# A first tile of 96 tokens in each layer, and a new order of the steps on four engines

### What does this kernel compute?

```python
x = x + _layernorm(_L0_attn_ref(_layernorm(x), ...))
...
for i in range(DEPTH):                                   # DEPTH 6, WINDOW 32
    x = attn_layer(shift_tokens(x), Wqkv[i], q_scale[i], k_scale[i], Wo[i]) + x
    x = ffn_layer(shift_tokens(x), ln_g[i], ln_b[i], W1[i], b1[i], W2[i], b2[i]) + x
...
def attn_layer(x, Wqkv, qs, ksc, Wo):                    # 16 heads of 64
    q, k, v = ...; q = l2norm(q) * qs; k = l2norm(k) * ksc
    q = q * cos * scale + rotate_half(q) * sin * scale
    k = k * cos * inv + rotate_half(k) * sin * inv       # inv = 1 / scale
    out = local_attention(q, k, v)                       # each window of 32 sees itself and the one before
    return out @ Wo
def ffn_layer(x, g, bln, W1, b1, W2, b2):
    xn = layernorm(x) * g + bln
    a, gate = jnp.split(xn @ W1 + b1, 2, -1)             # 341 each
    return a * gelu(gate) @ W2 + b2
```

### What was edited?

In each layer the first tile computes queries only from its 33rd token on (`first_query`), and from the second layer on also keys only from there (`first_key`); its first 32 tokens are a margin that holds masked keys or tokens computed before. The frames of the even cores move 32 tokens to the left, and the two halves are joined accordingly. Unit by unit, the steps of a first tile then work on 96 columns in place of 128, and its mixing product and copy of window 0 fall away. The lists of the engines are put in another order: GpSimd does scale 0 ahead of all additions of the pass, and the additions 0, 1 and 2 between the other steps; VectorE takes the first probability sum and inverse ahead of x1, and the second turn (flip 1) to the start of the next pass; ScalarE and TensorE have small moves. Cut to its core:

```diff
             self.eng.wait_ge(sem, value)
 
 TENSOR_STEPS = [
-    ("vo", 3, 2), ("vo", 0, 1), ("down", 0, 3), ("project", 0, 0), ("mix", 0, 2), ("mix", 2, 2), ("nback", 0, 1),
-    ("mix", 1, 2), ("mix", 3, 2), ("spread", 0, 1), ("project", 1, 0), ("score", 0, 1), ("score", 1, 1),
-    ("out", 0, 2), ("project", 2, 0), ("mean", 0, 2), ("vo", 1, 1), ("var", 0, 2), ("project", 3, 0), ("rows", 0, 2),
-    ("xturn", 0, 1), ("vo", 2, 1), ("hid", 0, 2), ("sums", 0, 0), ("refill", 0, 0), ("nturn", 0, 0),
+    ("vo", 3, 2), ("down", 0, 3), ("project", 0, 0), ("mix", 0, 2), ("mix", 2, 2), ("nback", 0, 1), ("mix", 1, 2),
+    ("mix", 3, 2), ("spread", 0, 1), ("project", 1, 0), ("score", 0, 1), ("score", 1, 1), ("out", 0, 2),
+    ("project", 2, 0), ("mean", 0, 2), ("vo", 1, 1), ("var", 0, 2), ("project", 3, 0), ("rows", 0, 2),
+    ("xturn", 0, 1), ("vo", 2, 1), ("hid", 0, 2), ("sums", 0, 0), ("refill", 0, 0), ("nturn", 0, 0), ("vo", 0, 0),
 ]
 VECTOR_STEPS = [
-    ("new", 0, 4), ("split", 0, 2), ("split", 1, 2), ("split", 2, 2), ("split", 3, 2), ("sine", 0, 1),
+    ("flip", 1, 3), ("new", 0, 4), ("split", 0, 2), ("split", 1, 2), ("split", 2, 2), ("split", 3, 2), ("sine", 0, 1),
     ("cosine", 0, 1), ("keyed", 0, 2), ("sine", 1, 1), ("cosine", 1, 1), ("max", 0, 2), ("lower", 0, 2),
-    ("max", 1, 2), ("lower", 1, 2), ("x1", 0, 3), ("psum", 0, 2), ("sine", 2, 1), ("cosine", 2, 1), ("veps", 0, 3),
-    ("psum", 1, 2), ("inverse", 1, 2), ("inverse", 0, 2), ("gain", 0, 3), ("sine", 3, 1), ("cosine", 3, 1),
-    ("flip", 0, 2), ("flip", 1, 2), ("gated", 0, 3), ("floor", 0, 1), ("gated", 1, 3), ("gated", 2, 3),
+    ("max", 1, 2), ("lower", 1, 2), ("psum", 0, 2), ("inverse", 0, 2), ("x1", 0, 3), ("sine", 2, 1), ("cosine", 2, 1),
+    ("veps", 0, 3), ("psum", 1, 2), ("gain", 0, 3), ("sine", 3, 1), ("cosine", 3, 1), ("flip", 0, 2),
+    ("inverse", 1, 2), ("gated", 0, 3), ("floor", 0, 1), ("gated", 1, 3), ("gated", 2, 3),
 ]
 SCALAR_STEPS = [
-    ("zcopy", 1, 2), ("zcopy", 3, 2), ("square", 0, 0), ("square", 1, 0), ("exp", 0, 1), ("xsq", 0, 2),
-    ("center", 0, 2), ("exp", 1, 1), ("vocopy", 1, 1), ("square", 2, 0), ("bias", 0, 2), ("vocopy", 2, 1),
-    ("xcopy", 0, 1), ("square", 3, 0), ("gelu", 0, 2), ("nevac", 0, 0), ("gelu", 2, 2), ("gelu", 1, 2),
-    ("move", 0, 1), ("move", 1, 1), ("vocopy", 3, 1), ("vocopy", 0, 0), ("zcopy", 0, 1), ("zcopy", 2, 1),
-    ("nrows", 0, 0),
+    ("zcopy", 3, 2), ("square", 0, 0), ("square", 1, 0), ("exp", 0, 1), ("xsq", 0, 2), ("center", 0, 2),
+    ("exp", 1, 1), ("vocopy", 1, 1), ("square", 2, 0), ("bias", 0, 2), ("xcopy", 0, 1), ("square", 3, 0),
+    ("vocopy", 2, 1), ("gelu", 0, 2), ("nevac", 0, 0), ("gelu", 2, 2), ("gelu", 1, 2), ("move", 0, 1), ("move", 1, 1),
+    ("vocopy", 3, 1), ("vocopy", 0, 0), ("zcopy", 0, 1), ("zcopy", 2, 1), ("nrows", 0, 0), ("zcopy", 1, 1),
 ]
 GPSIMD_STEPS = [
-    ("nroot", 1, 1), ("add", 3, 1), ("add", 1, 0), ("scale", 0, 1), ("scale", 1, 1), ("power", 0, 2), ("pnorm", 0, 1),
-    ("add", 0, 0), ("pnorm", 1, 1), ("add", 2, 0), ("nroot", 0, 0),
+    ("scale", 0, 1), ("add", 0, 0), ("scale", 1, 1), ("power", 0, 2), ("pnorm", 0, 1), ("add", 1, 0), ("add", 2, 0),
+    ("pnorm", 1, 1), ("nroot", 0, 0), ("nroot", 1, 0), ("add", 3, 0),
 ]
 SYNC_STEPS = [
-    ("swap", 1, 4), ("swap", 2, 4), ("swap", 3, 4), ("swap", 0, 3),
+    ("swap", 1, 5), ("swap", 2, 5), ("swap", 3, 5), ("swap", 0, 4),
 ]
 
 def unrolled(steps):
 
     passes = range(UNITS + max(lag for _, _, lag in steps))
-    return [(kind, n, i - lag) for i in passes for kind, n, lag in steps if 0 <= i - lag < UNITS]
+    steps_of = [(kind, n, i - lag) for i in passes for kind, n, lag in steps if 0 <= i - lag < UNITS]
+    return [(kind, n, u) for kind, n, u in steps_of if kind not in ("mix", "zcopy") or WIN * n >= first_query(u)]
 
 
 def layer_tile(u):
     return u // TT, u % TT
+
+
+def first_key(u):
+    layer, tile = layer_tile(u)
+    return WIN if tile == 0 and layer else 0
+
+
+def first_query(u):
+    return WIN if layer_tile(u)[1] == 0 else 0
 
 
...
+                    tile, lo = u % TT, first_key(u)
                     which, half = n // 2, slice(4 * (n % 2), 4 * (n % 2) + 4)
                     if which == 0:
-                        dst = k_hat[:, half, WIN + P * tile:WIN + P * (tile + 1)]
+                        dst = k_hat[:, half, WIN + P * tile + lo:WIN + P * (tile + 1)]
                     else:
-                        dst = q_hat[:, u % 2, half, :]
+                        dst = q_hat[:, u % 2, half, lo:]
                     pool.wait_ge(scored.sem, scored.all(u - 2, range(2)))
                     pool.wait_ge(rotated.sem, rotated.at(u, n))
                     pool.wait_ge(swapped[n], 32 * (u + 1))
-                    nc.gpsimd.tensor_tensor(dst, t12[:, n, 0, :].rearrange("p (c n) -> p c n", n=P),
-                                            t2[:, n, :].rearrange("p (c n) -> p c n", n=P), ALU.add).then_inc(added.sem, 1)
+                    nc.gpsimd.tensor_tensor(dst, t12[:, n, 0, :].rearrange("p (c n) -> p c n", n=P)[:, :, lo:],
+                                            t2[:, n, :].rearrange("p (c n) -> p c n", n=P)[:, :, lo:], ALU.add).then_inc(added.sem, 1)
...
-                    nc.vector.tensor_tensor(t12[:, n, part, :].rearrange("p (c n) -> p c n", n=P), ps_r[use_of("r", ("project", n, u))[0] % 2].rearrange("p (c n) -> p c n", n=P),
-                                            rot_l[:, layer % 2, n // 2, part, cols].unsqueeze(1).to_broadcast([P, 4, P]), ALU.mult).then_inc(signal.sem, 1)
+                    nc.vector.tensor_tensor(t12[:, n, part, :].rearrange("p (c n) -> p c n", n=P)[:, :, key:],
+                                            ps_r[use_of("r", ("project", n, u))[0] % 2].rearrange("p (c n) -> p c n", n=P)[:, :, key:],
+                                            rot_l[:, layer % 2, n // 2, part, P * tile + key:P * (tile + 1)].unsqueeze(1).to_broadcast([P, 4, P - key]), ALU.mult).then_inc(signal.sem, 1)
...
-                    k = k_hat[:, :, WIN + P * tile:WIN + P * (tile + 1)]
-                    nc.vector.tensor_tensor(k, k, ps_s.rearrange("p a (c n) -> p (a c) n", n=P), ALU.mult).then_inc(keyed.sem, 1)
+                    k = k_hat[:, :, WIN + P * tile + key:WIN + P * (tile + 1)]
+                    nc.vector.tensor_tensor(k, k, ps_s.rearrange("p a (c n) -> p (a c) n", n=P)[:, :, key:], ALU.mult).then_inc(keyed.sem, 1)
...
-                        ins = nc.tensor.matmul(ps_r[at % 2][:, P * j:P * (j + 1)], w_qk_sb[:, layer % 2, 4 * n + j, :], xs[:, WIN + P * tile:WIN + P * (tile + 1)], start=True, stop=True)
+                        ins = nc.tensor.matmul(ps_r[at % 2][:, P * j + key:P * (j + 1)], w_qk_sb[:, layer % 2, 4 * n + j, :], xs[:, WIN + P * tile + key:WIN + P * (tile + 1)], start=True, stop=True)
...
-                    for w in range(4):
+                    windows = range(lo // WIN, 4)
+                    for w in windows:
                         one = slice(64 * n + WIN * (w % 2), 64 * n + WIN * (w % 2 + 1))
-                        mask = band_bf[rows, 0 if tile == 0 and w == 0 else 1, :]
+                        mask = band_bf[rows, (2 if layer == 0 else 0) if lo == WIN * w and lo else 1, :]
...
-                        for w in range(4):
+                        for w in windows:
...
-                    if n == 0:
+                    if n == (2 if lo else 0):
...
-                        ins = nc.tensor.matmul(ps_out, vo[:, layer % 2, h, :], z[:, u % 2, h, :], start=(h == 0), stop=(h == HEADS - 1))
+                        ins = nc.tensor.matmul(ps_out[:, lo:], vo[:, layer % 2, h, :], z[:, u % 2, h, lo:], start=(h == 0), stop=(h == HEADS - 1))
...
-    frame = np.arange(SEQ) + (PREFIX if core % 2 else 0)
+    frame = np.maximum(np.arange(SEQ) + (PREFIX if core % 2 else -WIN), 0)
...
-    return np.stack([np.concatenate([halves[2 * b][:CUT], halves[2 * b + 1][CUT - PREFIX:]], 0) for b in range(BATCH)])
+    return np.stack([np.concatenate([halves[2 * b][WIN:WIN + CUT], halves[2 * b + 1][CUT - PREFIX:]], 0) for b in range(BATCH)])
```

More of the change, by code:

```diff
@@ L41 @@
 CUT = 344
-assert PREFIX + DEPTH * REACH <= CUT <= SEQ
+assert PREFIX + DEPTH * REACH <= CUT <= SEQ - WIN and PREFIX + WIN + (DEPTH - 1) * REACH <= CUT
 LN_EPS = 1e-5
@@ L440, in _ @@
             nc.gpsimd.memset(xs[:, 0:WIN + 1], 0.0).then_inc(set_up, 1)
-            nc.gpsimd.memset(x1s[:, 0:1], 0.0).then_inc(set_up, 1)
+            nc.gpsimd.memset(x1s[:, 0:WIN + 1], 0.0).then_inc(set_up, 1)
             nc.gpsimd.memset(k_hat[:, :, 0:WIN], 0.0).then_inc(set_up, 1)
             nc.gpsimd.memset(pt_away[:, :], 0.0).then_inc(set_up, 1)
+            nc.gpsimd.memset(xsq[:, 0:WIN], 0.0).then_inc(set_up, 1)
             pool.wait_ge(consts_in, 16 * CONSTS)
@@ L551, in step @@
                 layer, tile = layer_tile(u)
-                cols = slice(P * tile, P * (tile + 1))
+                lo = first_query(u)
                 if kind == "square":
@@ L672, in _ @@
```

(32 more changed lines are left out.)

42 lines of the change are left out of this document (22 added, 20 removed).

### What does the profiler show before the change?

One profiled execution on the slowest core, in us unless ns is written; L12 is line 12 of the kernel. 1 busy time (PEld: TensorE's weight loads), 2 busy tenths in 40 slices (PEclk: granted clock), 3 DMA queues, 4 the chain that ended last, 5 costly groups with the idle time before them and its releaser, 6 DMA issues.

```text
span 600.6 us, 13782 instructions; the slowest of 8 cores (590.1 to 600.6 us)
## 1 busy us (share of the span) xinstructions
PE 473.2 (79%) x5639; PEld 348.6 (58%) x5639; DVE 355.3 (59%) x811; ACT 294.1 (49%) x607; POOL 299.6 (50%) x260
## 2 busy tenths in 40 slices
PE   3579867678798788988888878888887988868562
PEld 1232335456586666757667666676675866647351
DVE  3577725565666756667566665666756766562403
ACT  2234542133657546474664745647556574552420
POOL 5001221756747656475674756647567465662101
PEclk9786886859899988998999999899999997975675
DMA  7600000611215112161121510215112111100000
GB/s 148 197 2 0 2 1 17 207 59 37 71 55 176 54 38 71 37 193 54 38 71 45 185 55 37 71 44 186 55 37 80 51 41 45 37 35 3 0 0 14
DMA packets 31547, 38.25 MB, mean 64 GB/s; under 512 B 4014, under 2 KB 20428, under 8 KB 30716
## 3 DMA queue, kind: packets, MB, share of 16 engines
q1 hardware_dynamic: 31484, 37.37, 19.2%
HBM read 18.29 MB, written 0.20 MB: 31 GB/s over the span
## 4 chain that ended last, share of the span: by engine, by line
PE 45%; DVE 18%; issue 12%; ACT 11%; DMA 7%; POOL 6%; SPq 1%; POOLq 0%; DVEq 0%; ACTq 0%
PE ps L1121 8%; PE ps L1127 7%; PE ps L1150 6%; DMA arena<-arena 6%; DVE arena L758 4%; PE ps L1055 4%; DVE k_hat L779 3%; PE ps L1110 3%; ACT L608 2%; DVE a_nmax L691 2%; ACT arena L587 2%; PE ps L890 2%; PE ps L1088 2%; POOL v_rstd L497 2%; PE ps L985 2%
## 5 line engine op out<-in xcount | busy, mean ns | idle before, releaser
L492 POOL TENSOR_TENSOR rnorm<-n_x,minus_half 128x16 f32<-128x16 f32 x36 | 104.1, 2906 | 21.7 <-DVE n_x L765 21.7
L474 POOL TENSOR_TENSOR k_hat<-arena 128x512 f32<-128x512 f32 x36 | 45.7, 1269 | 107.4 <-DMA arena<-arena 101.3
L758 DVE TENSOR_TENSOR arena<-ps,rot_l 128x512 f32<-128x512 f32 x144 | 92.5, 684 | 6.7 <-PE ps L1055 5.9
L1055 PE MATMUL ps<-xs,w_qk_sb 128*128 128x128 f32 x576 | 84.8, 294 | 4.3 <-DVE xs L825 3.3
L1055 PEld LDWEIGHTS ps<-xs,w_qk_sb 128*128 128x128 f32 x576 | 74.1, 201 | 15.5 <-DVE xs L825 10.7
L1127 PE MATMUL ps<-arena,vo 128*128 128x128 f32 x576 | 74.5, 291 | 1.9 <-issue 1.2
L1127 PEld LDWEIGHTS ps<-arena,vo 128*128 128x128 f32 x576 | 70.9, 204 | 5.2 <-ACT arena L587 2.3
L557 ACT ACTIVATE arena<-ps 128x512 f32<-128x512 f32 x72 | 43.1, 599 | 55.1 <-DVE arena L758 55.1
L1121 PE MATMUL ps<-pt,xtk 64*128 64x512 f32 x144 | 53.1, 695 | 14.2 <-ACT arena L587 9.7
L582 ACT ACTIVATE pt<-pt_away 32x256 f32<-32x256 f32 x144 | 59.8, 415 | 2.1
L587 ACT ACTIVATE arena<-ps 128x512 f32<-128x512 f32 x72 | 39.2, 596 | 38.1 <-PE ps L1121 38.1
(11 more groups left out here) (140 smaller groups left out, 790.9 us busy)
## 6 DMA issues: line engine op xcount, KB each, us to landing
arena<-arena SPq DMA_DIRECT2D x144, 128.0 KB, 2.1
w_qk_sb<-in_dram SPq DMA_DIRECT2D x6, 1024.0 KB, 5.9
w_vt_sb<-in_dram SPq DMA_DIRECT2D x6, 512.0 KB, 5.0
w_o_sb<-in_dram SPq DMA_DIRECT2D x6, 512.0 KB, 6.6
w_sb<-in_dram SPq DMA_DIRECT2D x6, 341.0 KB
rot<-in_dram SPq DMA_DIRECT2D x1, 768.0 KB, 7.9
w_sb<-in_dram SPq DMA_DIRECT2D x6, 128.0 KB
arena<-in_dram SPq DMA_DIRECT2D x1, 512.0 KB, 5.1
```

The source lines that it names most:

```text
L474: nc.gpsimd.tensor_tensor(dst, t12[:, n, 0, :].rearrange("p (c n) -> p c n", n=P), t2[:, n, :].rearrange("p (c n) -> p c n", n=P), ALU.add ...
L492: nc.gpsimd.tensor_tensor(rnorm[:, u % 2, heads], n_x[:, u % 2, heads], minus_half[:, :], ALU.pow).then_inc(n_rooted.sem, 1)
L758: nc.vector.tensor_tensor(t12[:, n, part, :].rearrange("p (c n) -> p c n", n=P), ps_r[use_of("r", ("project", n, u))[0] % 2].rearrange("p ...
L1055: ins = nc.tensor.matmul(ps_r[at % 2][:, P * j:P * (j + 1)], w_qk_sb[:, layer % 2, 4 * n + j, :], xs[:, WIN + P * tile:WIN + P * (tile + 1 ...
```

### How long did it take before?

| what | value |
|---|---|
| median of two runs | 602.89 us |
| the profiled execution: its time, its span | 602.96 us, 600.6 us |
| PE busy, weight loads busy | 473.2 us (79%), 348.6 us (58%) |
| DVE, ACT, POOL busy | 355.3, 294.1, 299.6 us |
| chain that ended last | PE 45%, DVE 18%, issue 12%, ACT 11%, DMA 7%, POOL 6% |
| granted clock of the profiled core, mean | 0.885 |

### What was predicted before the run?

A ring of waits across engines, no single engine, was taken to set each pass; 602.9 - 11 (order) - 12 (narrower tile) = 579.9, so 580 us, range 566 to 596.

### Did it help?

Faster: a run takes 3.1% less time than it did.

The changed kernel takes 582.96 us (median of 11 runs, 577.89 to 605.9) against 601.09 us (10 runs, 596.72 to 607.81). The ratio is 0.9687, with a 95% interval of 0.9637 to 0.9736: 3.1% faster. The profiled execution had a span of 581.4 us on its slowest core.

What follows compares the result with a forecast made beforehand.

Steps and rivals of the forecast that it cites:

- 11 us for the order: New order of steps over 19 passes: counted as 11 - 4 + 8 = 15 us less, taken as 11.
- 12 for the narrower tile: First tile on 96 tokens: some 2 us less for each of six layers, 12 us.
- The scaling behind an addition waits for the swap's DMA: GpSimd: scaling ahead of the additions takes this branch away, about 1.2 us in perhaps half of the passes.
- the ring: Cycle of waits across engines from output product through v_sum, feed-forward, projection and scores back; claimed to set each pass.
- The first sum ahead of x1: VectorE: taking the first probability sum before x1 leaves less to do before v_sum, 0.4 us per pass.
- The second turn behind the last gated product: VectorE: the turn now stands between the last gated product and the new x; may cost 0.2 us per pass.
- The strongest way to the other side: Delayed second turn, behind a later second GpSimd scaling, holds up moves and new x by 1.5 us per pass: 606 us; slower, 0.04.
- Scores, 0.5 us a layer: TensorE: a first tile sheds a quarter of a unit's 2.3 us of scores, so 0.5 us.
- The output product: TensorE: gains little from the narrower tile, since it runs at the pace of its weight loads.
- One mixing product and its copy: These fall away in a first tile, about 0.5 us per layer.
- the key scaling, projections and small steps: In a first tile, key scaling, projections and small feed-forward steps give another 1.0 us per layer.

### Why was the prediction right, and where its terms were off?

The forecast was 580 us, faster by over 2%; measured were 582.96 us, ratio 0.9687. The direction and the wait that it named were right. That the sum came out within 3 us is in part luck: its two halves, 11 us for the order and 12 for the narrower tile, were 16 and 3, and the two errors went opposite ways.

In what follows a pass is the stretch from one x1 (the residual sum) to the next, and v_sum is the variance step behind it. One execution of each kernel was read, 15 passes on each of 8 cores, so counts are of 120. A pass is at full clock where its granted clock is 1.00. The time is that of the slowest core; where the mean span is given, it is that of all eight.

**The main cause is the new order of the steps, and in it two moves that must go together: GpSimd scales the scores ahead of the additions that wait for the swap's DMA, and VectorE does the second turn of the probabilities later.** With all tiles kept at 128 tokens and only the lists changed the kernel took 587.8 us (ratio 0.9735) against 603.3 us for the kernel before in the same comparison. GpSimd's new list and the later second turn alone give 589.6 us (0.9769); by the mean span these two are some 12 of the order's 16 us (595.4 to 583.9, and 580.0 with all lists). GpSimd's list without the turn takes 609.9 us (1.0089), the turn without the list 602.9 us (0.9992).

**"The scaling behind an addition waits for the swap's DMA, and this branch enters the ring in perhaps half of the passes, at 1.2 us each": right, at 0.9 us each.** In 62 of 120 passes of the kernel before, x1 to v_sum was over 2.75 us, up to 4.12; in every kernel with the scaling first it is at most 2.65. Those 62 passes have 3.43 us in the mean and the others 2.56, which gives the 0.9. GpSimd's wait for the DMA fell from 101.3 to 11.5 us. The order gained more than its 11 us because two things stood in no term: the start, from the first layer's input to the first x1, became 2.3 us shorter (50.7 to 48.4), and fewer falls of TensorE's clock gave another 3.

**"The first sum ahead of x1 leaves 0.4 us less before v_sum": half the size, and priced without the clock.** The distance shrank by 0.22 us (2.56 to 2.34, in the changed kernel with and without the sum put back). Putting the sum back costs 9 us in the end time, of which passes at full clock explain 15 x 0.16 = 2.4 us; the stretch of 15 passes is 5.2 us longer in all (357.8 for 352.6), by more and longer passes below full clock. The mean span is 7.5 us longer; the remaining 2 to 4 us are not explained. The sum is safe there only because the scaling is early: with only GpSimd's list put back to the old one the changed kernel took 636.9 us.

**"The second turn behind the last gated product may cost 0.2 us a pass": wrong in sign.** It is the condition of the gain. GpSimd's new list puts the second normalization behind two more additions, and a turn left where it was holds the gated product for 1.2 us in the pass shown. The strongest way to the other side, 606 us, rested on this lateness of the second turn; it is real, and the turn's move is what takes it off. By itself the move is worth nothing, since in the kernel before nothing was late.

**"The narrower first tile gives 12 us": wrong by the size; 0 on the old order, 3 to 5 on the new one.** Alone it took 603.9 us (ratio 1.0024). On top of the new order it moves the ratio from 0.9735 to 0.9687, about 3 us, with intervals that overlap; the mean span moves from 580.0 us (579.1 to 580.8 by execution) to 574.7 (572.9 to 576.9), which do not. The terms of its sum, one by one:

- Scores, 0.5 us a layer: nothing. 52 products of a full tile (13 groups of four windows) took 0.90 us, and 39 of a cut one (13 groups of three) 0.89 us. A product has 32 columns of weights (64*32 in the rows below), and the four windows write to four different groups of 32 partitions. One takes 216 ns by the median and 52 of them fit into 0.90 us, so they run side by side, and leaving one of four out ends nothing earlier. The timeline of the changed kernel's core 1:

```profile
306.13 0.90 PE L1127 MATMUL ps<-k_hat,q_hat 64*32 64x64 f32 x52
...
330.16 0.89 PE L1127 MATMUL ps<-k_hat,q_hat 64*32 64x64 f32 x39
```

  The Trainium skill, "TensorE: Matmul & The Clock Gate", section "Part 3: Packing small matmuls — row/col tiling", says that small matmuls at different positions of the array run concurrently; the trace agrees, by these 52 and with 0.01 us saved by a quarter less work.

- The output product, "little": right. At full clock its 32 matmuls take 3.81 us on 96 columns and 3.84 on 128. Its weights have the same 128 columns in both, and the loads are busy for 3.65 of the 3.84 us.
- One mixing product and its copy, 0.5 us: right by size, in the one pair of passes read. In the changed kernel the stretch from project 0 to the key scaling is 4.28 us without it (346.90 to 351.18) and 4.77 with it (324.15 to 328.92).
- In all, passes at full clock became 0.72 us shorter on the old order and 0.60 on the new one, or 9 to 11 us in 15 passes. This is near the 12 forecast, though the scores gave nothing, so the key scaling, projections and small steps (1.0 us a layer in the forecast) must give more; they were not measured one by one. It is also where the forecast stopped.

**What was left out is TensorE's clock.** A narrower tile takes work from TensorE and leaves its waits, and TensorE then falls from 2.4 to 1.2 GHz more often. With the cut alone 46 of 120 passes are below full clock for 25 before; with the order alone only 5, with both 19. The means tell the price: with the cut alone such a pass takes 25.79 us, one at full clock 23.75. So on the old order passes at full clock give 10.8 us in 15, and the additional falls take 7.7 of them back. In one such pass TensorE was busy for 1.97 us of 5, behind a late v_sum, and then ran at half clock for 13.5 us. The Trainium skill, "TensorE: Matmul & The Clock Gate", section "What's actually happening", has it that "the default state is throttled, and activity releases the throttle"; the rows agree, both by these falls and by 66 added matmuls, whose output nobody reads, which took the kernel before to 594.5 us (0.9862) with 3 such passes, and the cut one to 593.5 us (0.983) with 8. Passes at full clock stayed about as long as they were (24.42 for 24.47 us, 23.94 for 23.75), so the added matmuls act by the clock.

Outside the 15 passes the clock takes more back. From the layers' first input to the first x1 every kernel with the cut takes 2 us or more longer than its pair without it (53.7 for 50.7 us, 50.4 for 48.4, and 54.8 for 50.4 with the added matmuls). Up to the first mixing product the pairs agree within 0.2 us. From there to x1 no core of a kernel with full tiles falls below a granted clock of 1.00, and in the kernel before they take 10.9 us. With the cut alone six of eight cores fall and take 13.9 to 15.7 us; the two that stay at 1.00 take 10.7. With the new order also six of eight fall. Behind the 16th x1 the kernel with the cut alone takes another 3.3 us longer (77.4 for 74.1), at a mean granted clock of 0.633 for 0.669. Why the narrower tile brings the fall before the first x1 stays open.

### What carries over to other kernels?

In a pipeline of engines that each work down a fixed list, look for the step that waits for a transfer and ask what stands behind it; moving it pays only if everything that it now delays is moved as well, so follow the displaced steps to the next engine before trusting the move. Taking columns off matmuls pays only where the array's time depends on them: not where the weights' loads set the pace, and not where several small matmuls run side by side. And work taken from TensorE while its waits stay may come back as a lower clock, so remove the waits first, and count the passes below full clock in both traces.

### What did the runs show that was not expected?

- 66 matmuls whose output nobody reads, added in TensorE's idle time to the 88 such that were there, made the kernel before faster by 1.4% (ratio 0.9862, interval 0.9761 to 0.9963) without touching any wait.
- The same wait has two prices. With the first probability sum behind x1 the wait for the swap's DMA cost 0.9 us before v_sum in half of the passes. With the sum ahead of x1 and GpSimd's old list the kernel took 636.9 us, with x1 2.7 us late in the pass read and 83 of 120 passes below full clock.
- The new order cut the passes below full clock from 25 to 5 of 120: of the 12.2 us that its 15 passes are shorter together, 15 x 0.59 = 8.9 us are in passes at full clock, and the other 3 come with the clock.
